# Depthwise 5x5 position term of a neighbourhood-attention block: 32x32 diagonals over three turned copies against 96x96 diagonals, and more taps on VectorE

## The edit

In the dilated stage TensorE does 11 taps instead of 18, each as one matmul with a 96x96 diagonal over the value image itself; a row block is 11 rounds of one tap, placed behind five tiles as 3, 2, 2, 2 and 2. The two turned copies and their six DMAs go. A row block uses one PSUM bank, alternating between two, and VectorE adds one bank in place of three. VectorE does 7 taps in each of the two stages. GpSimd builds the 11 diagonals in one instruction (before, 18 small ones in three). A float32 matmul of 448 columns is two instructions in the trace.

```diff
-LEPE_FIRST, LEPE_SECOND, LEPE_ROUNDS = 4, 3, 6
+LEPE_FIRST, LEPE_SECOND = 7, 7
+LEPE_ROUNDS = 25 - LEPE_FIRST - LEPE_SECOND
...
-                            for m, weight in enumerate(("lepe_w", "lepe_w1", "lepe_w2")):
-                                at = LEPE_PE + LEPE_ROUNDS * m
-                                pool.tensor_tensor(DG[:, m, :, :], w("ident32").rearrange("c (t k) -> c t k", t=1)
-                                                   .broadcast_to([C, LEPE_ROUNDS, 32]),
-                                                   w(weight, at, at + LEPE_ROUNDS).rearrange("c (t k) -> c t k", k=1)
-                                                   .broadcast_to([C, LEPE_ROUNDS, 32]), ALU.mult)
-
-                if which == 1:
-                    @block.sync
-                    def _(sp):
-                        for m, t in ((1, VR1), (2, VR2)):
-                            for r in range(3):
-                                sp.dma_start(t[head(r), :], Vp[head((r + m) % 3), :]).then_inc(rotated, 16)
+                            pool.tensor_tensor(DG[:, :, :], w("ident", 0, C)[0:C, :].rearrange("c (t k) -> c t k", t=1)
+                                               .broadcast_to([C, LEPE_ROUNDS, C]),
+                                               w("lepe_w", LEPE_PE, 25).rearrange("c (t k) -> c t k", k=1)
+                                               .broadcast_to([C, LEPE_ROUNDS, C]), ALU.mult).then_inc(diagonals, 1)
...
                         if u == 0:
-                            pe.wait_ge(rotated, 6 * 16)
+                            pe.wait_ge(diagonals, 1)
                         if t == 0:
-                            at_least(pe, joined, 3 * i)
-                        for m, image in enumerate((Vp, VR1, VR2)):
-                            rows_in = image_rows(image[:, :].rearrange("c (h w) -> c h w", w=PW), i, LEPE_PE + LEPE_ROUNDS * m + t)
-                            for r in range(3):
-                                ins = pe.matmul(PS[head((r + m) % 3), 4 + m, 0:CH], DG[head(r), m, t, :], rows_in[head(r)],
-                                                start=(t == 0), stop=(t == LEPE_ROUNDS - 1))
+                            at_least(pe, joined, i - 1)
+                        ins = pe.matmul(PS[0:C, 4 + i % 2, 0:CH], DG[:, t, :], image_rows(Vp3, i, LEPE_PE + t),
+                                        start=(t == 0), stop=(t == LEPE_ROUNDS - 1))
...
-                        for m in range(3):
-                            if m:
-                                dve.wait_ge(joined, 3 * i + m)
-                            dve.tensor_tensor(o, PS[0:96, 4 + m, 0:CH], o, ALU.add).then_inc(joined, 1)
+                        dve.tensor_tensor(o, PS[0:96, 4 + i % 2, 0:CH], o, ALU.add).then_inc(joined, 1)
```

More of the change, by code:

```diff
@@ L48 @@
     ("pos_w", 96, 9), ("pos_b", 96, 1), ("n1_w", 96, 1), ("n1_b", 96, 1), ("lepe_w", 96, 25), ("lepe_b", 96, 1),
-    ("lepe_w1", 96, 25), ("lepe_w2", 96, 25), ("ident32", 96, 32),
     ("qkv_wT", 96, 288), ("qkv_b", 96, 3), ("op_wT", 96, 96), ("op_b", 96, 1), ("n2_w", 96, 1), ("n2_b", 96, 1),
@@ L360, in new_attention @@
                     "p_turned", "p_kept", "mixed", "read_out", "dve_tapped", "convolved", "joined")]
-        rotated = sem("rotated")
+        diagonals = sem("diagonals")
         def at_least(eng, s, n):
@@ L367, in at_least, with attention @@
                 eng.wait_ge(s, n)
-        def attention(which, Q, Kp, Vp, V1, RES, mask, LED, VR1, VR2, DG):
+        def attention(which, Q, Kp, Vp, V1, RES, mask, LED, DG):
             NI, NJ = (7, 4) if which == 1 else (6, 6)
@@ L1446, in hybrid_kernel @@
             with ExitStack() as turned:
-                VR1, VR2 = [sbuf(turned, f"VR{m}_turned", [C, PW * PW]) for m in (1, 2)]
-                DG = sbuf(turned, "DG", [C, 3, LEPE_ROUNDS, 32])
+                XMF, XPF = sbuf(turned, "XMF", [C, L]), sbuf(turned, "XPF", [C, 58 * 58])
+                DG = sbuf(turned, "DG", [C, LEPE_ROUNDS, C])
                 new_phase("x_ready", "matmuls", "act_evacuated", "dve_evacuated", "landed", "pool_ready", "own_dve")
                 new_norm()
-                front(X, Q, Kp, Vp, V1, Q3, Kp3, Vp3, masks, LED, VR1[:, 0:L], VR2[:, 0:58 * 58])
+                front(X, Q, Kp, Vp, V1, Q3, Kp3, Vp3, masks, LED, XMF[:, :], XPF[:, :])
                 for which in (1, 2):
                     new_attention()
-                    attention(which, Q, Kp, Vp, V1, RES, masks[which], LED, VR1, VR2, DG)
+                    attention(which, Q, Kp, Vp, V1, RES, masks[which], LED, DG)
             new_phase("x_ready", "matmuls", "act_evacuated", "dve_evacuated")
@@ L1479, in shape_constants @@
     import numpy as np
-    k = {"ident": np.eye(128), "ident32": np.tile(np.eye(32), (3, 1))}
+    k = {"ident": np.eye(128)}
     for n, parts in ((96, 96), (192, 128)):
@@ L1536, in pack_weights @@
              fc1_b=c["fc1_b"].reshape(3, 128).T, fc2_wT=tiles(c["fc2_w"].T, 3))
-    for j in (1, 2):
-        p[f"lepe_w{j}"] = np.roll(p["lepe_w"], -32 * j, axis=0)
     for n in ("pos_b", "n1_w", "n1_b", "lepe_b", "op_b", "n2_w", "n2_b", "fc2_b"):
```

## What the kernel has to compute

```python
B, C, H, W = 4, 96, 56, 56              # HEADS = 3, 32 channels each
def _dw(x, w, b, pad):                  # one 5x5 filter for each channel
    out = jax.lax.conv_general_dilated(x, w, (1, 1), [(pad, pad), (pad, pad)], feature_group_count=x.shape[1], ...)
    return out + b[None, :, None, None]
...
def _na(q, k, v, kern, dil):            # attention over kern x kern neighbours, dil apart
    attn = jnp.einsum('bnhwc,bnhxwyc->bnhwxy', q, kn)
    a = jax.nn.softmax(...)
    return jnp.einsum('bnhwxy,bnhxwyc->bnhwc', a, vn)
# attention (7, 1), then attention (9, 6) on its result, plus _dw(v, lepe_w, lepe_b, 2); lepe_w is (96, 1, 5, 5)
```

## Baseline

| | |
|---|---|
| time, median of 3 runs (lowest, highest) | 1614.34 us (1613.84, 1614.75) |
| span of the profiled execution, slowest core (core 3) | 1608.3 us |
| spans of the other cores | 1565.9 to 1574.3 us, and 1602.6 us for core 7 |
| start of the dilated stage, core 3 | about 170 us |
| first instruction of VectorE behind it (L732): core 0, 1, 2 | 286.8, 289.7, 287.4 us |
| the same: core 3 | 326.0 us |
| the same: core 4, 5, 6, 7 | 289.3, 286.5, 289.1, 323.2 us |
| granted TensorE clock, 200 to 230 us: core 0, 1, 4 | 1.00 |
| the same: core 3 | 0.50 |
| one tap on VectorE (L666), min/median/max | 671/737/883 ns |
| one addition of a PSUM bank (L677), 21 in all | 620 ns |

### Its profile

One profiled execution on the slowest core, in us unless ns is written; L12 is line 12 of the kernel. 1 busy time (PEld: TensorE's weight loads), 2 busy tenths in 40 slices (PEclk: granted clock), 3 DMA queues, 4 the chain that ended last, 5 costly groups with the idle time before them and its releaser, 6 DMA issues. The chain is left out here.

```text
span 1608.3 us, 17310 instructions; the slowest of 8 cores (1565.9 to 1608.3 us)
## 1 busy us (share of the span) xinstructions
PE 1263.1 (79%) x5014; PEld 569.8 (35%) x5014; DVE 1294.6 (80%) x1467; ACT 855.7 (53%) x2284; POOL 1027.8 (64%) x700
## 2 busy tenths in 40 slices
PE   6999999997867778767776776777677767689877
PEld 3466444443323233223332322233222323233442
DVE  8567444354889999999999999999999999946557
ACT  0677433363355646565564555556555564445556
POOL 4122322101099999999999999999999999900000
PEclk9999955588978998999898889989989898999987
DMA  6300000000153333333332432443343344110000
GB/s 166 70 17 2 2 2 2 1 1 31 25 170 110 98 110 104 110 114 94 115 112 96 114 112 97 100 118 106 107 113 98 112 92 114 58 30 0 0 1 30
DMA packets 63500, 118.73 MB, mean 74 GB/s; under 512 B 4010, under 2 KB 61674, under 8 KB 62782
## 3 DMA queue, kind: packets, MB, share of 16 engines
q1 hardware_dynamic: 63406, 117.63, 25.9%
HBM read 110.66 MB, written 2.81 MB: 71 GB/s over the span
## 5 line engine op out<-in xcount | busy, mean ns | idle before, releaser
L1063 PE MATMUL PS<-Bb,WP 128*128 128x448 f32 x1344 | 642.5, 628 | 277.2 <-POOL Bb L1151 230.5
L1142 POOL TENSOR_TENSOR Bb<-DU,BR 128x896 f32<-128x896 f32 x336 | 693.6, 2094 | 1.5 <-DMA BR<-bc_rows 1.4
L1063 PEld LDWEIGHTS PS<-Bb,WP 128*128 128x128 f32 x1344 | 277.1, 217 | 639.7 <-POOL Bb L1151 281.6
L1188 DVE TENSOR_TENSOR_SCAN PS<-PS,Bb 128x898 f32<-128x898 f32 x231 | 466.5, 2020 | 4.9 <-ACT PS L1115 4.9
L1115 ACT ACTIVATE PS<-DL,Aneg 128x449 f32<-128x449 f32 x672 | 399.4, 625 | 0.0
L1194 DVE TENSOR_TENSOR Bb<-PS,CR 128x896 f32<-128x896 f32 x231 | 251.5, 1089 | 18.8
L1151 POOL TENSOR_TENSOR Bb<-Bb,CR 128x896 f32<-128x896 f32 x105 | 202.8, 1931 | 41.5 <-ACT hc L1091 30.3
L1188 DVE TENSOR_TENSOR_SCAN Bb<-PS,Bb 128x898 f32<-128x898 f32 x105 | 211.8, 2017 | 0.1
L1091 ACT ACTIVATE hc<-PS 128x2 f32<-128x2 f32 x198 | 33.8, 170 | 295.1 <-DVE Bb L1194 294.7
L1097 ACT ACTIVATE Bb<-hc 128x2 f32<-128x2 f32 x336 | 67.0, 199 | 66.0 <-DVE Bb L1194 58.0
L470 POOL COPY RB_again<-rinv_again 100x96 f32<-100x96 f32 x36 | 9.5, 264 | 111.3 <-DVE rinv_again L643 111.3
(11 more groups left out here) (274 smaller groups left out, 1749.6 us busy)
## 6 DMA issues: line engine op xcount, KB each, us to landing
BR<-bc_rows SPq DMA_DIRECT2D x112, 448.0 KB, 4.8
CR<-bc_rows SPq DMA_DIRECT2D x112, 448.0 KB, 4.0
VR_turned<-Vp SPq DMA_DIRECT2D x6, 544.5 KB, 9.0
M<-in_masks_dram SPq DMA_DIRECT2D x1, 1715.0 KB, 16.9
WP<-in_packed_dram SPq DMA_DIRECT2D x1, 1562.0 KB, 17.8
VR_turned<-in_x_dram SPq DMA_DIRECT2D x1, 1176.0 KB, 10.7
xg_save<-XG SPq DMA_DIRECT2D x1, 1176.0 KB, 6.3
XG_again<-xg_save SPq DMA_DIRECT2D x1, 1176.0 KB, 7.2
```

The lines of the kernel that those rows point to most:

```text
L1063: ins = pe.matmul(PS[0:128, Y_BANKS[k], 0:SW], w("ident"), Bb[n % N_BB][:, j, 1:], start=(first and j == 0), stop=(g == NGN - 1 and j == G ...
L1142: pool.tensor_tensor(Bb[n % N_BB][:, :, 1:], DU[:, slot:slot + 1, :].broadcast_to([128, GN, SW]), BR[:, j % N_ROWS, :, :], ALU.mult).then_ ...
L1188: dve.tensor_tensor_scan(b if on_pool(n) else a, a, b, 0.0, ALU.mult, ALU.add).then_inc(scanned, 1)
```

## A guess before measuring

Two cores at the low clock bound the kernel; with that gone, a core like core 1 sets it: 1574.3 + 17 us for longer TensorE work = 1591 us span, plus 6 us to time: 1597 us, range 1586 to 1620 us.

## On the chip

Change in run time: -1.5%.

The changed kernel takes 1588.47 us (median of 4 runs, 1585.19 to 1590.49), the kernel before 1614.55 us in the same comparison (4 runs, 1613.84 to 1616.06): ratio 0.9845, 95% interval 0.9819 to 0.9871, a gain of 26 us.

What follows compares the result with a forecast made beforehand.

Steps and rivals of the forecast that it cites:

- the two low cores: Dilated stage: cores 3 and 7 fall to 1.2 GHz and set the time; core 3's 34 us excess arises there.
- Which property keeps the clock: Dilated stage: diagonals filling more of each tile with large matmuls remove the low clock; slowest core becomes like core 1.
- The twelve 96x96 matmul instructions: Behind the dilated stage: 448-column matmuls in a row, at 326 us, returned core 3 to full clock within some microseconds.
- The price of the longer TensorE work: Dilated stage at full clock: mean tile from 3.16 to 3.64 us, +17 us over 35 tiles on every core.
- The step from span to time: Whole program: 6 us added between the slowest core's span of 1591 us and the time of 1597 us.
- VectorE's taps: First stage: added taps of 0.74 us go into VectorE's 0.92 us wait per tile; cost 0 to 4 us in all.
- The other side: Dilated stage: one core still falls to the low clock, 6.0 us a tile, +54 us, 1668 us; slower given 0.19.

Runs made afterwards that it cites:

- 7 and 7 taps: The kernel before with 7 taps on VectorE in each stage in place of 4 and 3, added ones repeating the last own tap: 1611.29 us, ratio 0.9973.

## Looking back

### Why the prediction was right

**The main cause.** TensorE's granted clock in the dilated attention stage. Before, in every execution at least one of the eight cores fell to 1.2 GHz, in the profiled one two cores, some 27 us into the stage and until its end about 129 us later; such a core spanned 1609.3 us in the median, a core that kept 2.4 GHz 1570.2 us, and the slowest sets the time. In the changed kernel, with 11 rounds of diagonals a row block (a round is what TensorE adds to the row block's sum in one go; before there were six), none of 32 (eight cores in four executions) fell, and they spanned 1582.4 us in the median. So a core at the full clock became 12 us longer while the time of the slowest became some 26 us shorter: 1614.55 to 1588.47 us. The prediction said this, faster at 1597 us (1586 to 1620), and named the two low cores as the cause.

**Which property keeps the clock: half right.** The prediction gave as the reason that the diagonals fill more of each tile, and with large matmuls. The number of rounds was right, the size of the matmuls was not, and it was luck that the change brought both. Six rounds of 96x96 diagonals, five taps left out, put 62 of 64 cores at the low clock and took 1621.19 us; eleven rounds of nine 32x32 diagonals put none of 56 there (mean clock of 0.880 or less; five lie between 0.887 and 0.899, and why is open), with a ratio of 0.9935 to the kernel before. The twelve 96x96 matmul instructions that brought a core back behind the stage showed that a long run of matmuls raised the clock; nothing there told whether their size did. The Trainium skill, page "TensorE: Matmul & The Clock Gate", section "The HAM clock gate", says that the low clock is the default and that recent activity releases it; the count of rounds agrees. But the profile's busy share does not tell which core keeps the clock: it reads 30.00 of 30.00 us on the core that stood at 0.50, and at 1.00 29.33 us on core 1 of the kernel before and 29.28 us with five rounds added. With more rounds come both more matmul time in a tile and the end of a hold within the next masks (three of them take 0.80 us behind one round, 0.34 us behind two); the runs do not tell these two apart.

**The price of the longer TensorE work: right in kind, too high.** Forecast: a tile from 3.16 to 3.64 us at the full clock, 17 us over the stage. Measured: 3.37 us a tile, and core 1 leaves the stage at 295.6 us, not 289.7 us. The step that was mis-sized took the pace and the tail of rounds with 32x32 diagonals (1.83 us for two) for the new ones. With eleven rounds of 32x32 diagonals it came as forecast: 3.49 us for a tile with two rounds, and core 1 left the stage at 307.2 us, 17.5 us later than before. With 96x96 diagonals the tile takes 3.22 us. One matmul in place of nine, and one bank per row block in place of three with a wait between, made the stage 11.6 us shorter at equal rounds.

**A term that was missing.** Behind the dilated stage the rest of the program grew, from 1284.6 to 1291.4 us on core 1, and from 1281.7 to 1285.9 us in the median of the eight profiled cores. Within it the selective scan, from GpSimd's first product to its last, went from 958.9 to 962.2 us on core 1. The prediction left this part as it was. The cause stays open. The loads of the scan's broadcast rows land on core 1 after 7.4 us in the median, 4.7 us before, but that does not make the scan longer by itself: on core 3 they land after 7.5 us, 4.8 us before, and its scan took 960.4 us, 961.2 us before. That the eight cores now load in step, where two were over 30 us behind, is a guess. The median of this part in the other profiles goes with it and does not prove it: 1279.8 us where the cores were as far apart as before (7 and 7 taps), 1283.5 to 1284.9 us in the three others.

**The step from span to time was too large.** The prediction added 6 us, the gap between one profile's span and the median of other executions. In the executions that list both, the time lies about 2 us above the slowest span (1588.73 against 1587.0 us). These terms, 11 us too much for the stage, 7 us too little behind it and 4 us too much for this gap, make the 9 us between 1597 and 1588; that they partly cancel is luck.

**VectorE's taps: right.** The prediction let them cost 0 to 4 us. They cost nothing: with 4 and 3 taps in place of 7 and 7, the changed kernel took 1589.80 us. In the first stage they went into VectorE's wait for ScalarE, which shrank from 20.1 to 9.8 us between 90 and 160 us on core 1, and is 20.1 us again with 4 and 3 taps.

**The other side did not come.** The prediction gave 0.19 to a slower kernel, above all by one core that falls while its tiles are longer, 1668 us. No core of 32 did. Its price was put too high by 9 us: a row block goes from 6 to 11 rounds over five tiles, one more round a tile and not 1.2, so that 30 tiles of 1.5 us add 45 us, not 54.

### What to carry to other kernels

On several cores look at the granted clock of each core by stage before counting work: a stage in which the slowest core stands at 0.50 and another at 1.00 is priced by the clock, and work that keeps TensorE at the full clock can pay for itself. Here even five redundant rounds a row block did (ratio 0.9935), while cutting the changed kernel's matmul work in the same stage, with five taps left out, made it slower (1621.19 us against 1588.47). Test the form of the matmuls and their number apart, as the one that looks responsible may not be.

### What had not been expected of the hardware

- A core that fell did not come back although its TensorE was then busy without a gap: 30.00 of 30.00 us at 0.50, from about 200 us to the end of the stage.
- Cores with the same instructions differ: 43 of 120 cases fell in the kernel before, on cores that change between executions. In the profiled execution core 3 fell and core 4 did not, with TensorE busy alike from 185 to 195 us (4.91 and 4.92 of 5 us on both).
- With six rounds the 96x96 form, with tiles slightly shorter than with nine 32x32 diagonals (4.07 against 4.19 us, at the low clock with TensorE busy throughout), fell in 62 of 64 cases. That the difference between 43 of 120 and 62 of 64 comes from so small a step is seen, not explained.
- The profiled execution of the changed kernel also has low stretches at the start of the first stage, 0.55 on core 3 from 70 to 90 us. They cost that core about 7 us ahead of the dilated stage, where the last row block starts at 161.6 us and on core 1 at 154.3 us; it recovered. The kernel before with five rounds added has such stretches too (0.58 to 0.64 from 70 to 80 us on three cores), so they do not belong to the new form. Core 3 left the dilated stage at 302.9 us, core 1 at 295.6 us, and yet core 1 had the longest span (1587.0 against 1585.3 us).
